# GpSimd adds the bias to returned attention scores, VectorE takes their maxima, and SyncE issues part of the weight loads

## The edit

- The addition of bias to the returned scores moves from VectorE (four instructions of 128x128 with the maximum) to GpSimd (sum_scores, one of 128x512); VectorE then takes the maxima of all four heads in one reduction (find_max).
- On GpSimd the first batch's sum stands at the end of its unit, behind v_lo_part, and the second batch's first in the next unit, ahead of the first pT_lo_part. In the last unit of a group the first batch's sum stands between the second and third weight chunk, and in the second unit of a group the second's stands behind the first chunk of w_o.
- On VectorE the second batch's maxima are taken one step later, behind the low part of k; at the end behind two feed-forward outputs.
- The third and fourth chunk of w_qkv of groups 1 to 7 are loaded by SyncE (last_qkv), in the last unit of the group before, around the return of its first scores; GpSimd loaded them before. SyncE's loop goes over groups instead of units.
- The feed-forward loads move from the start of unit 29's trips to behind the return of its first scores.
- ScalarE makes the first pT_hi of unit 1 ahead of two exponentials, and takes the parts of the last unit's probabilities in another order.

```diff
@@ -447,6 +450,9 @@
                 scores_in(v, 0)
+                turn_rest(v)
+
+            def turn_rest(v):
                 scores_out(v, 1)
@@ -463,6 +469,29 @@
                 turn_in(v, 5)
+
+            def last_qkv(g, c):
+
+                sp.wait_ge(raw_split, g * (2 * NC) + c - 1)
+                rows = w_qkv[c * P:(c + 1) * P, :]
+                kv = rows[:, NH * D:].rearrange("p (a n) -> p a n", a=2)[:, :, bass.ds(g * D, D)]
+                sp.dma_start(raw[:, c % 2, 0:HPG * D], rows[:, bass.ds(g * (HPG * D), HPG * D)]).then_inc(last_loaded[c % 2], 16)
+                sp.dma_start(raw[:, c % 2, HPG * D:QKV_W].rearrange("p (a n) -> p a n", a=2), kv).then_inc(last_loaded[c % 2], 16)
+
+            def unit(v):
+                turn_v(v)
+                turn_first(v)
+                turn_second(v)
+
+            def last_of_group(g):
+                v = g * QUADS + QUADS - 1
+                turn_v(v)
+                scores_out(v, 0)
+                last_qkv(g + 1, 2)
+                scores_in(v, 0)
+                last_qkv(g + 1, 3)
+                turn_rest(v)
+                turn_second(v)
 
@@ -497,10 +526,17 @@
             turn_second(0)
-            with sp.Fori(1, UNITS - 3) as v:
-                turn_v(v)
-                turn_first(v)
-                turn_second(v)
+            for v in range(1, QUADS - 1):
+                unit(v)
+            last_of_group(0)
+            with sp.Fori(1, NKV - 1) as g:
+                for q in range(QUADS - 1):
+                    unit(g * QUADS + q)
+                last_of_group(g)
+            unit(UNITS - QUADS)
+            turn_v(UNITS - 3)
+            scores_out(UNITS - 3, 0)
+            scores_in(UNITS - 3, 0)
             sp.wait_ge(qkv_mm, PROJ_OUTS * (UNITS - QUADS + 1))
@@ -508,10 +544,9 @@
             sp.dma_start(bias_bc[:], b_ffn.rearrange("(a n) -> a n", a=1).broadcast_to([P, HID])).then_inc(bias_loaded, 16)
-            for v in range(UNITS - 3, UNITS - 1):
-                turn_v(v)
-                turn_first(v)
-                turn_second(v)
+            turn_rest(UNITS - 3)
+            turn_second(UNITS - 3)
+            unit(UNITS - 2)
             turn_v(UNITS - 1)
@@ -562,9 +597,7 @@
                 pool.wait_ge(raw_split, g * (2 * NC) + n + 1)
-                if n + 2 < NC:
-                    load_qkv(g, n + 2)
-                elif n + 2 < 2 * NC:
+                if n + 2 < 2 * NC:
                     load_o(g, n + 2 - NC)
@@ -573,17 +606,19 @@
                         v_lo_part(g * QUADS - 1)
-
-                    pool.wait_ge(raw_loaded[c % 2], g * 96 - 96 + 32 * (c // 2 + 1))
+                        sum_scores(g * QUADS - 1, 0)
+
+                    if c < 2:
+                        pool.wait_ge(raw_loaded[c % 2], g * 64 - 32)
+                    else:
+                        pool.wait_ge(last_loaded[c % 2], g * 32)
                     split(raw[:, c % 2, :], wqkv_hi[:, c, :], wqkv_lo[:, c, :], g * (2 * NC) + SETUP + c + 1)
-                    if c < 2:
-                        load_after(g, c)
 
...
                 else:
-                    pool.wait_ge(raw_loaded[h % 2], g * 96 - 32 + 16 * (h // 2 + 1))
+                    pool.wait_ge(raw_loaded[h % 2], g * 64 - 32 + 16 * (h // 2 + 1))
                 split(raw[:, h % 2, 0:HID], wo_hi[:, h, :], wo_lo[:, h, :], g * (2 * NC) + SETUP + NC + h + 1)
@@ -591,6 +626,20 @@
                                    ALU.subtract).then_inc(pT_lo_done, 1)
+
+            def sum_scores(u, b):
+
+                pool.wait_ge(s_in[b], u * 16 + 16)
+                pool.wait_ge(bias_ready, group_count(u))
+                by_head = score_tile(b).rearrange("p (i h c) -> p h i c", i=P // BLK, h=HPG)
+                pool.tensor_tensor(by_head, by_head, bias[:, :, P:SEQ].rearrange("p h (i c) -> p h i c", c=BLK),
+                                   ALU.add).then_inc(scores_summed, 1)
+
+            def pT_lo_first(u):
+                sum_scores(u - 1, 1)
+                pT_lo_part(u, 0)
+                pT_lo_part(u, 1)
+                pT_lo_part(u, 2)
 
@@ -601,15 +650,16 @@
             def plain_body(u):
-                for c in range(CHUNKS):
+                pT_lo_first(u)
+                for c in range(3, CHUNKS):
                     pT_lo_part(u, c)
                 v_lo_part(u)
+                sum_scores(u, 0)
 
...
                 u = g * QUADS
-                for c in range(3):
-                    pT_lo_part(u, c)
+                pT_lo_first(u)
                 pool.wait_ge(scores_biased, g * (BIASED * QUADS))
@@ -618,12 +668,15 @@
                 v_lo_part(u)
+                sum_scores(u, 0)
 
...
                         load_after(g, NC + h)
+                    if h == 0:
+                        sum_scores(u, 1)
                     pT_lo_part(u + 1, h)
@@ -633,9 +686,11 @@
                 v_lo_part(u + 1)
+                sum_scores(u + 1, 0)
                 plain_body(u + 2)
                 if not last:
-                    for c in range(CHUNKS):
+                    pT_lo_first(u + 3)
+                    for c in range(3, CHUNKS):
                         pT_lo_part(u + 3, c)
@@ -665,16 +720,21 @@
                     v_lo_part(0)
+                if h == 3:
+                    sum_scores(0, 0)
                 split_o(0, h)
...
             for u in range(1, QUADS - 1):
-                for c in range(CHUNKS):
+                pT_lo_first(u)
+                for c in range(3, CHUNKS):
                     if u == 1 and c in (3, 5):
...
                 v_lo_part(u)
-            for c in range(CHUNKS):
+                sum_scores(u, 0)
+            pT_lo_first(QUADS - 1)
+            for c in range(3, CHUNKS):
                 pT_lo_part(QUADS - 1, c)
@@ -702,6 +762,8 @@
                     pT_lo_part(UNITS, j - 1)
+                if j == 1:
+                    sum_scores(UNITS - 1, 1)
             for p in range(2, QUADS):
@@ -762,7 +824,8 @@
                 for _, n, s in head_slices(e):
-                    ins = act.activation(s, s, ACT.Exp, bias=negmax[:, n:n + 1], scale=-1.0, accum_out=rowsum[:, n:n + 1])
+                    ins = act.activation(s, s, ACT.Exp, bias=negmax[:, n:n + 1], scale=1.0 if e % 3 == 2 else -1.0,
+                                         accum_out=rowsum[:, n:n + 1])
                 ins.then_inc(exp_done, 1)
@@ -818,9 +881,12 @@
                 if attn:
+                    if is_second(u):
+                        pT_hi_part(u, 0)
                     exps(u - 1, 3)
                     exps(u - 1, 4)
-                    pT_hi_part(u, 0)
+                    if not is_second(u):
+                        pT_hi_part(u, 0)
                 for i in range(PROJ_OUTS + lag - 2):
@@ -901,12 +967,12 @@
             pT_hi_part(u, 0)
+            pT_hi_part(u, 1)
             normalise(u - 1, 2)
             exps(u - 1, 5)
-            pT_hi_part(u, 1)
+            pT_hi_part(u, 2)
             normalise(u - 1, 3)
             oT_hi_part(u, 0)
-            pT_hi_part(u, 2)
             pT_hi_part(u, 3)
@@ -1066,23 +1132,24 @@
                     dve.wait_ge(bias_ready, group_count(u))
-                if part == 2:
-                    dve.wait_ge(s_in[b], u * 16 + 16)
-                else:
-                    if b == 1:
-                        dve.wait_ge(p_turned, u * CHUNKS + 2)
-                    elif not is_first(u):
-                        dve.wait_ge(p_turned, u * CHUNKS - 1)
-                    dve.wait_ge(s_mm, u * BIASED + 3 * b + part + 2)
+                if b == 1:
+                    dve.wait_ge(p_turned, u * CHUNKS + 2)
+                elif not is_first(u):
+                    dve.wait_ge(p_turned, u * CHUNKS - 1)
+                dve.wait_ge(s_mm, u * BIASED + 3 * b + part + 2)
                 dve.sem_inc(dve_marks, 1)
                 for h, n, s in head_slices(e):
-                    if part == 2:
-                        raw_scores, to_add = s, bias[:, h, P:SEQ].rearrange("p (i c) -> p i c", c=BLK)
-                    else:
-                        raw_scores, to_add = ps[:, score_bank(u, 3 * b + 1 + part), (h % 2) * SEQ:(h % 2 + 1) * SEQ], bias[:, h, :]
+                    raw_scores, to_add = ps[:, score_bank(u, 3 * b + 1 + part), (h % 2) * SEQ:(h % 2 + 1) * SEQ], bias[:, h, :]
                     ins = dve.tensor_tensor_reduce(out=s, in0=raw_scores, in1=to_add, scale=-1.0, scalar=BIGGEST, op0=ALU.add,
...
                 ins.then_inc(scores_biased, 1)
+
+            def find_max(u, b):
+
+                dve.wait_ge(scores_summed, u * 2 + b + 1)
+                n = 4 * (2 * b + 1)
+                dve.tensor_reduce(negmax[:, n:n + HPG], score_tile(b).rearrange("p (i h c) -> p h i c", i=P // BLK, h=HPG),
+                                  AX_XY, ALU.max, negate=True).then_inc(scores_biased, 1)
 
@@ -1154,7 +1221,8 @@
                         invert_sums(u - 1, 2)
-                        add_bias(u - 1, 5)
+                    if attn and i == 1:
```

(6 more changed lines are left out.)

## The computation

```python
scores = jnp.einsum('bqhgd,bkhd->bhgqk', q, k) * scale
bias = -slopes[:, :, None, None] * jnp.sqrt(jnp.maximum(rel, 0))   # rel = pos_q - pos_k
bias = jnp.where(rel[None, None] >= 0, bias, -jnp.inf)
attn = softmax(scores + bias[None], axis=-1)
x = x + einsum('bhgqk,bkhd->bqhgd', attn, v).reshape(B, S, NH * D) @ w_o      # q, k, v from layernorm(x) @ w_qkv
y = layernorm(x); hits = softmax(y @ centroids.T / TEMPERATURE) > THRESHOLD
x = x + where(any(hits, 1)[:, None] & any(hits, 0)[assignments][None, :], y @ weight.T + bias, 0)
```

## The kernel as it stood

| | |
|---|---|
| median of 3 runs | 1274.94 us (1273.82 to 1277.54) |
| the profiled execution | 1272.32 us, span in the trace 1270.7 us |
| TensorE matmul | 1238.5 us busy, 97% |
| TensorE weight load | 1029.3 us, 81% |
| VectorE | 787.2 us, 62% |
| ScalarE | 751.9 us, 59% |
| GpSimd | 520.2 us, 41% |
| mean granted clock of TensorE | 0.996 |
| DMA | 142 GB/s over the span |

### Profiler output for the unedited kernel

The page is one execution under the profiler, slowest core; times in us unless marked ns, Lnnn a source line. Parts: engine busy times, 40 slices in busy tenths (PEclk is TensorE's granted clock), DMA queues, the critical chain, the costliest instruction groups (busy, mean ns, idle before and its releaser), DMA issues.

```text
span 1270.7 us, 21113 instructions
## 1 busy us (share of the span) xinstructions
PE 1238.5 (97%) x5880; PEld 1029.3 (81%) x5880; DVE 787.2 (62%) x2086; ACT 751.9 (59%) x2171; POOL 520.2 (41%) x476
## 2 busy tenths in 40 slices
PE   9899999999999999999999999999999999999988
PEld 8688878887788878887888878888788878888777
DVE  7777656566555565656565566555655566668577
ACT  5776566565555656665556656664566566556443
POOL 4422636226342545226352455325452364233213
PEclk9899999999999999999999999999999999999999
DMA  5543535444453444444443444534444444523203
GB/s 199 178 132 123 161 119 182 140 135 142 152 173 123 141 160 154 157 140 132 165 155 118 161 160 149 166 124 149 142 155 149 138 160 154 168 83 116 92 9 133
DMA packets 205530, 180.71 MB, mean 142 GB/s; under 512 B 12096, under 2 KB 158784, under 8 KB 205504
## 3 DMA queue, kind: packets, MB, share of 16 engines
q1 hardware_dynamic: 199680, 162.04, 38.8%
q0 software_dynamic: 5824, 18.36, 4.9%
HBM read 101.45 MB, written 78.91 MB: 142 GB/s over the span
## 4 chain that ended last, share of the span: by engine, by line
issue 34%; PE 31%; POOL 21%; DVE 5%; ACT 4%; DMA 4%; POOLq 1%; SPq 0%; DVEq 0%; ACTq 0%
PE ps L1385 29%; POOL ring L592 11%; POOL wqkv_lo L551 2%; POOL wo_lo L551 2%; POOL v_lo L598 2%; POOL wqkv_hi L549 2%; ACT prob L765 1%; DMA vT<-turned_s 1%; PE ps L1405 1%; DMA turned<-ring_whole 1%; POOL wo_hi L549 1%; ACT prob L777 1%; POOL raw L557 1%; POOL raw L560 1%; DVE vT L1083 1%
## 5 line engine op out<-in xcount | busy, mean ns | idle before, releaser
L1385 PE MATMUL ps<-xnT,wqkv_hi 128*128 (+2 forms) x1560 | 483.3, 391 | 1.7 <-DVE kT L1005 1.3
L592 POOL TENSOR_TENSOR ring<-ring_whole,pT_hi 128x512 fp32r<-128x512 f32 x189 | 246.1, 1302 | 522.3 <-ACT pT_hi L756 522.0
L1385 PEld LDWEIGHTS ps<-xnT,wqkv_hi 128*128 128x128 f32 x1560 | 289.2, 188 | 67.4 <-DVE kT L1005 6.1
L1385 PE MATMUL ps<-xnT,wqkv_lo 128*128 (+1 forms) x780 | 303.3, 389 | 0.0
L765 ACT ACTIVATE prob<-prob,negmax 128x256 f32<-128x256 f32 (+1 forms) x384 | 177.1, 463 | 187.5 <-DVE negmax L1083 187.5
L1385 PE MATMUL ps<-wo_hi,oT_hi 128*128 128x512 f32 x512 | 200.1, 391 | 0.8 <-DVE acc L1062 0.8
L1385 PE MATMUL ps<-wo_lo,oT_hi 128*128 128x512 f32 x512 | 199.6, 390 | 0.0
L1385 PE MATMUL ps<-wo_hi,oT_lo 128*128 128x512 f32 x512 | 199.2, 389 | 0.0
L756 ACT ACTIVATE pT_hi<-ring_whole 128x512 fp32r<-128x512 f32 x189 | 118.0, 625 | 129.9 <-DMA ring_whole<-turned 88.3
L1062 DVE TENSOR_TENSOR acc<-ps,acc 128x512 f32 (+1 forms) x128 | 88.2, 690 | 146.6 <-PE ps L1385 146.2
L1385 PEld LDWEIGHTS ps<-xnT,wqkv_lo 128*128 128x128 f32 x780 | 146.9, 188 | 30.8
(11 more groups left out here) (155 smaller groups left out, 1788.4 us busy)
## 6 DMA issues: line engine op xcount, KB each, us to landing
turned<-ring_whole SPq DMA_DIRECT2D x189, 256.0 KB, 2.1
ring_whole<-turned SPq DMA_DIRECT2D x189, 256.0 KB, 2.9
turned_v<-vT SPq DMA_DIRECT2D x32, 256.0 KB, 2.0
turned_s<-prob SPq DMA_DIRECT2D x32, 256.0 KB, 2.0
prob<-turned_s SPq DMA_DIRECT2D x32, 256.0 KB, 2.7
turned_s<-vT SPq DMA_DIRECT2D x32, 256.0 KB, 2.0
vT<-turned_s SPq DMA_DIRECT2D x32, 256.0 KB, 3.8
vT<-turned_v SPq DMA_DIRECT2D x31, 256.0 KB, 2.7
```

The source lines that it names most:

```text
L592: pool.tensor_tensor(ring_slot(c), whole_slot(c), pT_hi[:, c % 2, :].bitcast(F32), ALU.subtract).then_inc(pT_lo_done, 1)
L1385: ins = pe.matmul(dst, l, r, start=start and m == 0, stop=stop and m == n - 1)
```

## A guess before measuring

It took TensorE, computing through 97% of the span, as the bound, so only its gaps count: -7 - 3 - 1.5 + 1 = -10.5 turned 1274.9 into 1264.5 us, shaded to 1265.5, between 1260.5 and 1273.

## On the chip

The edit saved 1.7% of the run time.

The changed kernel takes 1253.76 us (median of 4 runs, 1251.83 to 1256.66), 0.9831 of the kernel before (95% interval 0.9807 to 0.9856): 21.6 us less than the 1275.35 us measured beside it. Its profiled span is 1251.6 us against 1270.7 us, so the traces have 19.1 us to explain (the two traced executions took 1253.28 and 1272.32 us).

What follows compares the result with a forecast made beforehand.

Steps and rivals of the forecast that it cites:

- Boundaries: 7 us of 9.5 us: Between start and end: of 9.5 us that TensorE waits in 13 waits, 7 us come back.
- One gap for each boundary: At a group boundary: TensorE pays 0.92 us some seven microseconds after ScalarE's 7.75 us wait for the maxima.
- The cause: At a group boundary: GpSimd's weight splits stretch VectorE's bias additions to 1.92 us; with the change, maxima come about 3 us sooner.
- two transfers: At a group boundary: SyncE issues two transfers per group in GpSimd's place; no separate gain stated.
- The addition of 1.3 us ahead of GpSimd's subtraction: Later units: TensorE waits 1.3 us in 16 of 31, 21 us, giving about 1285 us; chance of slower 0.11.
- The end, 3 us: At the end: output and reciprocals go before the returned scores, ending ScalarE's 3.35 us wait; gain 3 us.
- The start, 1.5 us: At the start, where ScalarE's order changes: a gain of perhaps 1.5 us.
- The later feed-forward loads, a cost of 1 us: At the feed-forward loads, which the change issues later: they may cost 1 us.

## Afterwards

### Why the prediction was wrong: the right place, at half its size

The prediction said 1265.5 us with 1260.5 to 1273; measured were 1253.8 us. It was right that the kernel gets faster, that gaps of TensorE at the group boundaries are what can be won, and that the end gives a few microseconds. Between start and end lie 25 like units, and each is measured here from the start of TensorE's first product to the same start one unit later; the shortest take 35.56 us. The terms of the sum, so measured:

- *Boundaries: 7 us of 9.5 us.* This is the step that failed. Of 9.5 us that TensorE's list of waits has between start and end, 7 were to come back. Measured were 14.6 us, from 909.0 to 894.4 us over 25 units, and there were 20.0 us to be had, as 25 units without loss take 889.0 us. The list counts idle time from the end of the matmul before. The rows give a matmul 0.39 us while the next starts 0.23 us after it (two of them from the kernel before, below), so each wait is listed about 0.16 us too short, and a delay shorter than that isn't listed at all. The busy time told the same half: in the 880 us from 156 to 1036 TensorE counted as idle for 10.3 us. The Trainium skill warns of this on "Perfetto Trace Analysis", Identifying the Most-Contended Engine: matmul busy time is no good measure of the headroom, because matmuls are pipelined; this trace agrees, with 20.0 us of loss where the busy time shows about half.

```profile
337.62 0.39 PE L1385 MATMUL ps<-wo_lo,oT_hi 128*128 128x512 f32 x1
337.85 0.39 PE L1385 MATMUL ps<-wo_hi,oT_lo 128*128 128x512 f32 x1
```

- *One gap for each boundary.* The prediction priced 0.92 us. The first unit of a group lost between 2.2 and 2.9 us: besides that wait, in six of seven units one of 0.2 to 0.96 us some 16 us later in the unit, at the last chunk of probabilities, and delays of 0.1 to 0.3 us that the list leaves out, at the fourth weight chunk and at k among others. In the changed kernel all of them are gone, to 0.2 us over seven units.
- *The cause was named, but the gain was credited to the wrong part.* VectorE's bias addition of the returned scores stretched to 1.92 us instead of 0.28 us while GpSimd split weights, and ScalarE waited 7.75 us for it. Moving the addition to GpSimd cures that. So does moving the loads of two weight chunks to SyncE: the prediction counted two transfers and gave them no price of their own, but four issues leave GpSimd, 3.9 us with the waits ahead of them, so that its splits end 4.0 us sooner and meet almost no addition. With the loads alone moved, the kernel took 1254.6 us, 0.9855 of before, and the 25 units 18.6 us less. With the loads and the order of the end, but no addition on GpSimd, it took 1251.5 us, 0.983 of before, the same ratio as the whole change has. With the addition moved and the loads left on GpSimd, it took 1258.7 us, 0.989 of before, and the 25 units gave 7.3 us, as TensorE then waits at each of seven boundaries for the fourth weight chunk, up to 1.1 us and 7.2 us in all. That 7.3 us is close to the 7 us forecast is partly luck: the first units gave 8.7 us and the second ones lost 1.3. So the main cause of the gain is that the issue of the loads left GpSimd: it alone gives 18.6 us in the 25 units, more than the 14.6 us of the whole change, and the addition on GpSimd, which gives 7.3 us without it, takes 4.0 us away beside it.
- *The addition of 1.3 us ahead of GpSimd's subtraction.* The prediction named this, at 1.3 us in 16 units, as the way to a slower kernel. It happens, but among the 25 units only where GpSimd also splits the output weights, in the second unit of a group: there the changed kernel is 3.9 us slower, over six such units, than the kernel with the loads alone, and 3.0 us slower than the kernel before.
- *The end, 3 us:* 3.8 us measured. The new order of VectorE and ScalarE there gave 5.6 us when it was tried alone, and that kernel took 1266.6 us, 0.9951 of before.
- *The start, 1.5 us:* none; it was 0.3 us longer, and it varies by more among the traces, from 155.6 to 156.6 us in five kernels and 158.3 us in the one whose clock was at half from 12.0 to 15.4 us, so the 0.3 us is no finding. *The later feed-forward loads, a cost of 1 us:* those units became 0.9 us shorter.

The second unit in the changed kernel's timeline, GpSimd and then TensorE, shows the cost of the addition:

```profile
483.05 1.29 POOL L635 TENSOR_TENSOR vT<-vT,bias 128x512 f32<-128x512 f32 x1 [3.45 <-DMA vT<-turned_s]
484.29 1.29 POOL L627 TENSOR_TENSOR ring<-ring_whole,pT_hi 128x512 fp32r<-128x512 f32 x1
485.56 0.61 POOL L584 TENSOR_SCALAR wo_hi<-raw 128x512 fp32r<-128x512 f32 x1
486.26 1.30 POOL L586 TENSOR_TENSOR wo_lo<-raw,wo_hi 128x512 fp32r<-128x512 f32 x1
488.23 0.59 POOL L595 DMA_DIRECT2D raw<-in_L_attn_w_o  x1 [0.66 <-POOL wo_lo L586]
488.84 1.29 POOL L627 TENSOR_TENSOR ring<-ring_whole,pT_hi 128x512 fp32r<-128x512 f32 x1
...
490.18 0.50 PE L1453 MATMUL ps<-pT_hi,v_hi 128*128 128x512 f32 x1 [0.81 <-POOL ring L627]
```

GpSimd works in a row from 483.05 on, apart from 0.66 us ahead of the load's issue, and the second low part comes only after the addition, a split and the issue of a load. TensorE waits 0.81 us for it.

The end of the changed kernel is 1.8 us longer than with the new order alone. By the starts of its matmuls, 0.8 us of that arises where TensorE waits 0.89 us for a low part on GpSimd, whose list there has the last addition ahead of it, and 1.1 us in a stretch at half clock, which the last section tells of. This doesn't show that the end would be shorter without the addition: with the loads and the order, but no addition on GpSimd, the end took 94.4 us, as there VectorE's last additions took up to 1.37 us and TensorE waited 2.3 us for the low part behind them. What stays open: why the units around the feed-forward loads became shorter. They took 107.2 and 107.4 us in the two kernels that have both the later loads and the addition on GpSimd, and 108.1 to 108.7 us in the four with neither; no run has one alone.

### What to carry to other kernels

Where TensorE is the limit, find its own time for one repeated unit from the best of them, and compare every other unit with it, start to start: the difference is the whole that can be won, while the list of waits and the busy share show only a part of it. When a change has several parts that remove the same delay, their gains don't add up: try each alone before crediting one. Work moved to an engine that runs in order costs most where that engine already has its other peak, here the second unit of a group.

### What the runs showed of the hardware

In these kernels VectorE's addition of bias to scores in SBUF, 128x128, took 0.28 us in the median and up to 1.92 us while GpSimd ran a subtraction of 128x768 on SBUF; that one ended 0.15 us after the subtraction did. The same instruction on scores in PSUM, 128x256, took 0.43 us at most, at any time. The reduction that replaces it, with one input in SBUF, stayed between 0.64 and 0.69 us in all 64 instances, beside GpSimd's work too. The Trainium skill states this rule on "SBUF — State Buffer", Who interferes with whom: two SBUF inputs on VectorE contend with a GpSimd instruction that reads SBUF; at most one, outside its 2-port modes, doesn't. The rows agree. The first batch's additions from SBUF (nanoseconds, shortest, median, longest), before:

```profile
L1083 DVE CUSTOM_DVE_ANT_0 prob<-prob,bias x128: 247/285/1925, 41.6 to 1198.7; 128x128 f32<-128x128 f32 x128
```

and the first batch's reductions after:

```profile
L1151 DVE TENSOR_REDUCE negmax<-prob x32: 642/644/687, 42.8 to 1182.9; 128x4 f32<-128x512 f32 x32
```

TensorE's granted clock fell to half, 1.2 GHz, for a short stretch near the end in the kernel before, the changed one, and those with the loads alone and with the loads put back; with the new order of the end but no addition on GpSimd it didn't. Before and after the change, the stretches with the fall in them (us, busy time of each engine, then the granted clock, 0.66 and 0.72):

```profile
1209.00:1214.00 5.00, 5.00 (x16) 3.92 (x17) 2.38 (x5) 4.12 (x16) 1.29 (x1) 0.66 0.00 0
```

```profile
1224.00:1230.00 6.00, 6.00 (x27) 4.96 (x26) 3.48 (x13) 3.15 (x17) 0.01 (x1) 0.72 0.01 1
```

In the kernel before it fell about 1 us behind the end of the wait of 2.7 us for the feed-forward output, and with the loads alone moved about 1 us behind the same wait, there 4.1 us; with the new order of the end alone that wait is gone, and so is the fall. In the changed kernel TensorE's last listed wait of the attention lies 27 us ahead of the fall, and what brought it on is open.
